# Five of 26 weight-split subtractions moved from VectorE to GpSimd, between gathers

### Which function is being tuned?

```python
e = jnp.stack([tbl_0[ids[:, 0]], ..., tbl_39[ids[:, 39]]], axis=1)      # 2048 x 40 x 32
xi, xj = e[:, iidx, :], e[:, jidx, :]                                   # the 780 pairs i < j
z = jnp.einsum('bpd,pde,bpe->bp', xi, bilinear_matrices, xj)            # 780 matrices 32 x 32
h = jnp.concatenate([z, dense_ctx], axis=1)
h = jnp.maximum(h @ W_top1 + b_top1, 0.0)                               # 796 -> 512
h = jnp.maximum(h @ W_top2 + b_top2, 0.0)                               # 512 -> 256
y = h @ W_top3                                                          # 256 -> 1
```

### What was edited?

GpSimd makes the tails of pieces 9 and 11 after its gathers of block e = 3 of chunk 0 (the 32nd gather), and those of pieces 15, 16 and 17 after the gathers of e = 5 (the 48th). Ahead of each batch it waits until all gathers in flight have landed, and behind it until its last tail is done. VectorE makes the other 21 tails, in the same steps as before. A second semaphore, `pool_split`, counts GpSimd's tails; the readers of `W` and the loads into `raw` wait for both counts.

```diff
--- before.py
+++ after.py
@@ -106,6 +106,18 @@
 SPLIT_BY = [SPLIT_START + sum(SPLIT_AFTER[:g]) for g in range(NG)]
 assert all(SPLIT_BY[g] >= pieces_of_tile(g, members(g)[-1]) for g in range(NG))
 assert SPLIT_BY[-1] + SPLIT_AFTER[-1] == PIECES
+
+
+POOL_TAILS = {3: (9, 11), 5: (15, 16, 17)}
+POOL_PIECES = [n for pieces in POOL_TAILS.values() for n in pieces]
+
+
+def split_counts(pieces):
+
+    by_pool = sum(n < pieces for n in POOL_PIECES)
+    return pieces - by_pool, by_pool
+
+
 
 
 TURN_STEP = {4: 2, 5: 6, 6: 12, 7: 20, 8: 28, 9: 36}
@@ -258,6 +270,7 @@
         hot_split = sem("hot_split")
         heads_split = sem("heads_split")
         weights_split = sem("weights_split")
+        pool_split = sem("pool_split")
         turned = sem("turned")
         turn_free = sem("turn_free")
         tails = sem("tails")
@@ -293,7 +306,8 @@
                 sp.dma_start(idx[c % 2][:, :], t_ids[c]).then_inc(idx_in[c % 2], FULL)
 
             def load_top():
-                sp.wait_ge(weights_split, PIECES)
+                for done, count in zip((weights_split, pool_split), split_counts(PIECES)):
+                    sp.wait_ge(done, count)
                 sp.dma_start(w1, t_w1.rearrange("(t p) h -> p t h", p=P)).then_inc(mlp_in, FULL)
                 sp.dma_start(w2, t_w2.rearrange("(t p) h -> p t h", p=P)).then_inc(mlp_in, FULL)
 
@@ -394,6 +408,19 @@
                                 in_offset=bass.IndirectOffsetOnAxis(
                                     ap=idx[par][:, bt * GATHERED * PER + f:bt * GATHERED * PER + f + 1], axis=0),
                             ).then_inc(gathered[e % E_RING], FULL)
+                    if first:
+                        if e in POOL_TAILS:
+                            for d in range(e - E_RING + 1, e + 1):
+                                pool.wait_ge(gathered[d % E_RING], (d // E_RING + 1) * ROWS_PER_BLOCK * FULL)
+                            for n in POOL_TAILS[e]:
+                                split_tails(n)
+                            pool.wait_ge(pool_split, POOL_PIECES.index(n) + 1)
+
+            def split_tails(n):
+                part = slice(EMB + n * RAW, EMB + (n + 1) * RAW)
+                pool.wait_ge(heads_split, n + 1)
+                nc.gpsimd.tensor_tensor(W[half[1 - n % 2], part], raw[n % RAW_RING], W[half[n % 2], part].bitcast(F32),
+                                        ALU.subtract).then_inc(pool_split, 1)
 
             for c in range(CHUNKS):
                 pool.wait_ge(idx_in[c % 2], (c // 2 + 1) * FULL)
@@ -462,7 +489,10 @@
                 elif g == FIRST[n]:
                     pe.wait_ge(s_in[slot], ((c - 1) * S_USES[slot] + S_RANK[n] + 1) * (P // EMB) * FULL)
                 if first:
-                    pe.wait_ge(weights_split, pieces_of_tile(g, members(g)[-1]))
+                    by_dve, by_pool = split_counts(pieces_of_tile(g, members(g)[-1]))
+                    pe.wait_ge(weights_split, by_dve)
+                    if by_pool:
+                        pe.wait_ge(pool_split, by_pool)
                 for a in members(g):
                     end = tile_end(g, a)
                     last = pe.matmul(t_ps[:, (g + par) % 2, a, :], W[:, end - P:end], S[:, slot, a, :],
@@ -595,7 +625,10 @@
             def load_piece(n):
                 s = n % RAW_RING
                 if n >= RAW_RING:
-                    act.wait_ge(weights_split, n - RAW_RING + 1)
+                    by_dve, by_pool = split_counts(n - RAW_RING + 1)
+                    act.wait_ge(weights_split, by_dve)
+                    if by_pool:
+                        act.wait_ge(pool_split, by_pool)
                 act.dma_start(raw[s], t_m[half[s % 2], n * RAW:(n + 1) * RAW]).then_inc(raw_in[s], FULL)
 
             def load_hot(b):
@@ -787,7 +820,8 @@
                         mask(c + 1, MASK_AFTER[g])
                     if first:
                         for n in range(SPLIT_BY[g], SPLIT_BY[g] + SPLIT_AFTER[g]):
-                            split_tails(n)
+                            if n not in POOL_PIECES:
+                                split_tails(n)
 
             dve.wait_ge(hot_ids_in, FULL)
             nc.vector.tensor_scalar(qp_int[:, 0, :], ids_int, WAYS.bit_length() - 1, None, ALU.logical_shift_right).then_inc(qp_cut, 1)
```

### What does the profiler show before the change?

How to read it: one execution, slowest core, us unless ns; L and a number is a source line. 1 busy time by engine, 2 the same in 40 slices (tenths; PEclk the granted TensorE clock), 3 DMA queues, 4 the chain that set the end, 5 groups by cost and what they waited for, 6 DMA issues and landing times.

```text
span 732.0 us, 15551 instructions
## 1 busy us (share of the span) xinstructions
PE 671.0 (92%) x6272; PEld 492.9 (67%) x6272; DVE 592.6 (81%) x608; ACT 221.0 (30%) x484; POOL 490.2 (67%) x516
## 2 busy tenths in 40 slices
PE   5676789889999999989999999989999999999998
PEld 4444556567766777767776677657776677677775
DVE  6698988778888888878888788878887788867884
ACT  5556543122412323123411304222331224111101
POOL 5777777777777777677767777577757777674000
PEclk9698999999999999999999999999999999999999
DMA  7443252553536433562436343363336534352210
GB/s 202 106 101 94 64 159 71 157 152 86 141 94 169 124 84 102 157 165 76 135 91 180 101 114 102 112 179 101 87 99 170 138 97 132 95 155 68 73 44 1
DMA packets 78055, 83.79 MB, mean 114 GB/s; under 512 B 16648, under 2 KB 62480, under 8 KB 77984
## 3 DMA queue, kind: packets, MB, share of 16 engines
q1 hardware_dynamic: 59200, 66.87, 29.6%
q0 software_dynamic: 16384, 8.42, 8.4%
q10 hardware_dynamic: 2400, 7.51, 3.8%
HBM read 64.31 MB, written 18.42 MB: 113 GB/s over the span
## 4 chain that ended last, share of the span: by engine, by line
PE 51%; DMA 17%; DVE 13%; issue 8%; SPq 8%; ACT 2%; ACTq 0%; DVEq 0%
PE t_ps L468 18%; PE z_ps L482 16%; DMA s_rows<-HL 13%; DVE prod L769 8%; PE mlp_ps L504 7%; SPq L322 7%; PE hot_ps L431 4%; DMA S<-s_rows 3%; DVE W L733 2%; PE mlp_ps L451 2%; DVE picked L755 2%; PE turn_ps L414 1%; DVE HL L738 1%; PE mlp_ps L519 1%; PE hot_ps L519 1%
## 5 line engine op out<-in xcount | busy, mean ns | idle before, releaser
L391 POOL DMA_INDIRECT E<-in_tbl,idx x512 | 490.0, 957 | 179.9 <-issue 153.1
L769 DVE TENSOR_TENSOR prod<-t_ps,X 128x1024 f32<-128x1024 f32 (+1 forms) x440 | 507.3, 1173 | 117.0 <-PE t_ps L468 99.5
L468 PE MATMUL t_ps<-S,W 128*128 128x256 f32 x1680 | 288.0, 302 | 33.9 <-DVE prod L769 16.6
L468 PEld LDWEIGHTS t_ps<-S,W 128*128 128x128 f32 x1680 | 226.5, 191 | 96.8 <-DVE prod L769 53.0
L482 PE MATMUL z_ps<-prod,picks 128*32 128x256 f32 x3360 | 217.7, 386 | 0.2 <-ACT z L654 0.2
L482 PEld LDWEIGHTS z_ps<-prod,picks 128*32 128x32 f32 x3360 | 102.7, 110 | 71.5 <-issue 2.2
L504 PE MATMUL mlp_ps<-z,stage 128*128 128x256 f32 x392 | 96.7, 384 | 0.0
L654 ACT ACTIVATE z<-z_ps 128x256 f32<-128x256 f32 x48 | 18.5, 385 | 196.4 <-PE z_ps L482 196.4
L504 PEld LDWEIGHTS mlp_ps<-z,stage 128*128 128x128 f32 x392 | 70.9, 193 | 7.4
L624 ACT ACTIVATE X<-turn_ps 128x256 f32<-128x256 f32 x80 | 30.6, 383 | 119.8 <-PE turn_ps L417 110.0
L647 ACT ACTIVATE apart<-qp,cols 128x256 f16<-128x256 f16 x112 | 50.7, 503 | 2.4
(11 more groups left out here) (48 smaller groups left out, 204.2 us busy)
## 6 DMA issues: line engine op xcount, KB each, us to landing
S<-s_rows SPq DMA_DIRECT2D x280, 128.0 KB
s_rows<-HL SPq DMA_DIRECT2D x70, 256.0 KB
E<-in_tbl,idx POOLq DMA_INDIRECT x512
qp<-qp_rows SPq DMA_DIRECT2D x28, 256.0 KB
stage<-in_m ACTq DMA_DIRECT2D x26, 240.0 KB, 3.6
stage<-in_w SPq DMA_DIRECT2D x1, 1792.0 KB
z<-in_hot ACTq DMA_DIRECT2D x2, 512.0 KB, 5.1
dense<-in_dense SPq DMA_DIRECT2D x8, 128.0 KB
```

Source lines behind the costliest of these rows:

```text
L391: pool.indirect_dma_start(out=E[:, e % E_RING, bt, s * EMB:(s + 1) * EMB], out_offset=None, in_=tables[f], in_offset=bass.IndirectOffsetOn ...
L468: last = pe.matmul(t_ps[:, (g + par) % 2, a, :], W[:, end - P:end], S[:, slot, a, :], start=True, stop=True)
L769: nc.vector.tensor_tensor(prod[:, g % PROD_RING, 0:size, :], t_ps[:, (g + par) % 2, 0:size, :], X[:, x_slot(m, par), :].unsqueeze(1).broad ...
```

### What were the times without the change?

| | before |
|---|---|
| median of 3 runs | 738.05 us (737.98 to 738.53) |
| profiled execution: its time, its span | 733.82 us, 732.0 us |
| TensorE matmuls (PE) busy | 671.0 us (92%) |
| VectorE (DVE) busy | 592.6 us (81%) |
| GpSimd (POOL) busy, all gathers | 490.2 us (67%) |
| ScalarE (ACT) busy | 221.0 us (30%) |
| tails of W (line 733, 64x960), x26 | 30.0 us on VectorE, 1153 ns each |
| piece load, issue to landing | 3.6 us |

### What was expected?

It took VectorE as nearly always busy in chunk 0, but a blocked load on ScalarE to set TensorE back 6.5 us there; late gathers added about 1 us: +7.5 us, 745.5 us, range 741 to 751.

### What happened to the run time?

The edit cost 1.4% of the run time.

| | before | after |
|---|---|---|
| median | 738.01 us (4 runs) | 747.3 us (741.75 to 751.57, 4 runs) |
| after / before | | 1.0136, 95% interval 1.0092 to 1.018 |
| profiled execution: time, span | 733.82, 732.0 us | 741.75, 739.9 us |
| VectorE's tails of W | 26, 30.0 us | 21, 27.5 us |
| GpSimd's tails of W | | 5, 2.2 to 3.2 us each |

The account below looks back on a forecast made before the run.

Parts of the forecast that it names:

- The sum: Whole kernel: 6.5 us for TensorE in chunk 0 plus about 1 us for late gathers, +7.5 us, 745.5 us.
- The blocked load: ScalarE, chunk 0: head 20 blocked until GpSimd's tail 15 at 81.8 us; chunk 0 falls back about 6.5 us.
- GpSimd's own cost: GpSimd, chunk 0: landing waits of 2 us and tails of 2.3 us each put it 15.5 us behind.
- The late gathers: Gather 104 and its transposition: 10.2 us of slack, less the landing, overdrawn by about 1 us with TensorE 6.5 us late.
- VectorE's relief: VectorE, chunk 0: five fewer tails at 1.16 us remove 5.8 us, helping only if nobody waits for the late tails.
- its rival: Late tails fall into waits ScalarE has anyway; VectorE's 5.8 us come off, 732.3 us; chance of faster 0.05.
- The strongest way to the other side: ScalarE, chunk 0: its existing waits absorb the late tails, 5.8 us come off, 732.3 us; chance of faster 0.05.

Follow-up runs that it names:

- second trace: The changed kernel, unaltered, measured and traced once more on the same chip: 746.1 us (9 runs) against 738.94, ratio 1.0102 (1.0065 to 1.0139).

### Why was the prediction right, and where it was not?

**The cause.** The change made the kernel 1.0 to 1.4% slower (747.3 against 738.0 us, and 746.1 against 738.9 in a second measurement), because two engines in program order had to wait. ScalarE stood 8.0 us in front of head 20, since the load ahead of it reuses the raw slot of piece 15, whose tail GpSimd had not made. And GpSimd's gathers fell 15.3 us behind (gather 49 from 71.22 to 86.49 us), more than their slack (10.2 us before, from the issue of gather 104 to the transposition that reads it, less the landing). With pieces 18, 19 and 20 in place of 15, 16 and 17, for which no load waits, and 12 gathers left out so that GpSimd was nearly back on time (the gather that had begun at 140.99 us began at 144.42), the kernel took 738.6 us against 738.4, ratio 1.0015 (0.9975 to 1.0054). With the pieces exchanged alone it took 742.1 (1.0048 to 1.0124), with the gathers left out alone 745.5 (1.0042 to 1.0162). TensorE never waited for one of GpSimd's tails itself: in the changed kernel's trace only ScalarE's heads and GpSimd's own next gathers waited for them.

**The sum.** Said: 7.5 us slower. Measured: 9.3 and, in the second measurement, 7.2 us.

**The blocked load: right, in place and size.** Said: tail 15 at 81.8 us, head 20 blocked until then, the last copy for block 6 at 85.1, chunk 0 back by 6.5 us. Measured: head 20 at 81.45, the copy at 84.75. Block 7's transposition moved from 85.03 to 93.09 us, and 1.15 of these 8.06 us were there at block 4 already, ahead of GpSimd's first tail, so 6.9 us are of the change.

**GpSimd's own cost: right.** Said: 2 us for the landing, 2.3 us for one tail, 15.5 us in all. Measured: 1.59 and 1.72 us for the landing, a median of 2.24 us for one tail, but up to 3.15 where VectorE's tails were in the way, 15.3 us in all. The GPSIMD Engine Reference of the Trainium skill (section 3, Performance versus the Vector engine) has such an operation, at 2048 elements, 1.96 times as long as on VectorE; here, at 960, it was 2.241 / 1.153 = 1.94 times, so the trace agrees.

**The late gathers: right as an addition, with the landing too small.** Said: the gathers, 15.5 us late against 10.2 us of slack less about 2 us for the landing, cost 1 us beyond the 6.5 us by which TensorE is late anyway. So the 7.5 us are not two full delays added up: they are nearly the larger of the two, 6.5 us for the blocked load and 15.5 - 8.2 = 7.3 us for the gathers. Measured: the transposition of block 6 in chunk 1 waited 1.43 us for its gathers and ran 9.84 us later than before, since it ran 4.5 us after the last of them was issued (156.49 + 0.95 us), not 2. In the second trace TensorE came later and its matmuls did not wait there at all. What the prediction did not draw out is what the overlap means for a repair: with the blocked load removed alone, the gathers were still late, that transposition ran at 161.59 us and not at 152.10, and the kernel stayed 0.86% slower than before.

**The step that missed: VectorE's relief and the hold-ups were both put at nothing.** The prediction gave VectorE's 5.8 us only to its rival, as someone waits for the late tails, and it had no term for what GpSimd's subtractions do to VectorE's own. With the five tails dropped (zeros in their place, no subtraction on GpSimd) the kernel took 735.1 against 738.9 us, 0.995 (0.9921 to 0.9979): the relief is worth 3.7 us. None of it was left with GpSimd subtracting and both delays removed (738.6 us). So a gain and a loss of about the same size were both left out, and that the sum came so near owes something to luck.

Two things eat the relief in the traces. A tail on VectorE that meets one on GpSimd is held up: VectorE's 21 tails took 27.5 us in the changed kernel, where 21 times 1.153 is 24.2. The two made under GpSimd's first batch took 4.43 us instead of 2.34; VectorE's timeline there, before and then after:

```profile
52.40 2.34 DVE L733 TENSOR_TENSOR W<-stage,W 64x960 fp32r<-64x960 f32 x2
```

```profile
51.80 4.43 DVE L766 TENSOR_TENSOR W<-stage,W 64x960 fp32r<-64x960 f32 x2 [1.04 <-ACT W L652]
56.26 1.23 DVE L802 TENSOR_TENSOR prod<-t_ps,X 128x1024 f32<-128x1024 f32 x1
```

And GpSimd's first batch blocks a load as well: the load of piece 17, just ahead of head 14, needs the raw slot of piece 9. With only pieces 9 and 11 on GpSimd the kernel took 739.6 us against 738.4; ScalarE stood 3.63 us at that head and VectorE 2.47 us behind it, while only one VectorE tail was held up, by 0.4 us. With both delays removed the wait at that head was 1.30 us. How the lost relief divides between held-up tails, this load and the slower stretches of TensorE behind them stays open: no run took one of them away alone while GpSimd still subtracted.

**TensorE's clock** was not in the sum either, and no run tells its share apart. Windows of the kernel before and then of the changed one (columns: stretch, length, busy time and instructions of PE, PEld, DVE, ACT and POOL, granted clock, DMA share, GB/s):

```profile
81.00:84.00 3.00, 2.85 (x30) 1.94 (x26) 2.94 (x4) 2.94 (x5) 2.36 (x3) 1.00 0.57 151
84.00:90.00 6.00, 4.17 (x38) 3.17 (x39) 5.91 (x7) 2.27 (x5) 4.51 (x5) 1.00 0.16 28
```

```profile
81.00:84.00 3.00, 0.72 (x4) 0.54 (x4) 1.52 (x1) 1.76 (x3) 2.92 (x2) 0.99 0.31 82
84.00:90.00 6.00, 4.55 (x26) 3.05 (x27) 5.91 (x6) 5.86 (x10) 5.12 (x4) 0.50 0.31 85
```

TensorE was busy 0.72 of the 3 us from 81 to 84, while it waited for ScalarE, and the granted clock of the next 6 us was 0.50, the 1.2 GHz level, where before it was 1.00, 2.4 GHz. The same four matmuls of a group take 1.22 us instead of 0.74.

**The strongest way to the other side** was that ScalarE's waits absorb the late tails, 732.3 us. It failed at head 20, where no wait of ScalarE stood before and 8 us stood after.

### What carries over to other kernels?

Before work moves to an idle engine, follow every semaphore that it used to signal: a result needed late (tail 15, by TensorE at group 32, 98.87 us before) may be what frees a buffer that another engine, which waits in program order, needs much earlier. Reckon the helper's own slack as well, with its drain and its restart, and don't add two delays that run side by side: take the larger, and expect the other to appear when the first is mended. Here even the pieces that delayed neither head 20 nor the gathers beyond their slack won nothing: the load of another piece waited for them, and GpSimd's operation held up VectorE's of the same kind.

### What did the runs show of the hardware?

- A subtraction with both inputs in SBUF on VectorE and one on GpSimd do not run side by side. With pieces 18, 19 and 20 in the second batch, VectorE's tail, 1.15 us alone, started at 81.12 us under a GpSimd tail that had begun at 80.59 and took 2.26. That one ended at 82.85, and 82.85 + 1.15 = 84.00 against the measured end, 83.86. VectorE's next tail, from 86.28 us, met GpSimd's third, 86.03 to 88.28: 88.28 + 1.15 = 89.43 against 89.29. So each was held until GpSimd's was done and then ran at about full speed. GpSimd's tail between the two, begun at 82.92, took 3.03 us and not 2.25. The SBUF page of the Trainium skill (SBUF — State Buffer, section SBUF: two separate sides) calls the port pair that both share an exclusive lock, which a VectorE operation with two SBUF inputs needs against a GpSimd operation that reads SBUF; the trace agrees, and VectorE's products, with one input in PSUM, took 1.2 us under the same GpSimd batch as elsewhere.
- The first gather after a batch of tails took 1.58 us on GpSimd, in both batches of both traces of the changed kernel, where most take 0.94.
- Waiting for gathers in flight took between 1.59 and 4.38 us, from one trace and batch of the changed kernel to the next.
